# Row sums by transposes, rows from 11 on summed flat, eight hi buffers late, and three resident panels with four rotating banks

### Which function is being tuned?

```python
lambda_max = 1.0 + relu(lambda_)
alpha = (2.0 * lambda_max - 2.0) / lambda_max
beta = 2.0 / lambda_max
Ak = alpha * I + beta * adj
row_sum = Ak.sum(axis=1)
d = power(row_sum, -0.5);  d = where(isinf(d), 0.0, d)
A = d[:, None] * Ak * d[None, :]
out = layernorm(x + A @ x, axis=-1)
```

### What does the change do?

Row sums: four transposes of the folded sums and a reduction on VectorE take the place of four matmuls with a column of ones; where a row has no held block, one partition is transposed and the reduction is left out. Rows from 11 on hold no block (15 blocks on and above the diagonal become flat, and are loaded twice). From step 11 on two slots serve as four more hi buffers. Three panels are resident instead of four, and four banks rotate instead of three; the lags grow by one. The final step takes rows 11 to 15 first. The constants of the number of split halves change. A plain product waits for y only, a split one for its parts too.

```diff
-BANKS = 3
-LAG = 2
+BANKS = 4
+LAG = 3
-RESIDENT = 4
-TURN_LAG = 2
-STATS_LAG = 4
-NORM_LAG = 9
+RESIDENT = 3
+TURN_LAG = 3
+STATS_LAG = 5
+NORM_LAG = 10
+FLAT_FROM = 11
+WIDE_FROM = 11
+WIDE_SLOTS = 2
...
+        if row == np_:
+            again.sort(key=lambda x: (x.r < np_ - RESIDENT - 2, x.r))
...
-            for r in range(np_ - d):
+            for r in range(min(np_ - d, FLAT_FROM)):
...
-        vector = 0.6 * gathers + 2.4 * len(st.sums) + (6.0 if st.ups else 2.7 * self.np_)
-        tensor = 3.41 * products + (2 if st.ups else 0.64 * self.np_)
-        even = int((tensor - vector) / 1.557)
+        vector = 0.6 * gathers + 2.44 * len(st.sums) + (6.2 if st.ups else 2.4 * self.np_)
+        tensor = 3.41 * products + (1 if st.ups else 0.64 * self.np_)
+        even = int((0.97 * tensor - vector) / 1.43)
         if st.t < self.np_ // 2:
-            even = min(even, int((tensor - LOAD_US * loads + 6) / 0.427))
+            even = min(even, int((tensor - LOAD_US * loads + 4) / 0.31))
...
-            forced = [b for x in st.items for b in x.blocks if b.c < st.t]
+            oldest = st.t if st.ups else st.t - 1
+            forced = [b for x in st.items for b in x.blocks if b.c < oldest]
...
+    def hi_buf(self, n):
+        return n % HI_BUFS if n < self.wide_half else (n - self.wide_half) % (HI_BUFS + 2 * WIDE_SLOTS)
...
-                pe.wait_ge(y_ready, b.c + 1)
+                if len(b.halves) < 2:
+                    pe.wait_ge(y_ready, b.c + 1)
...
                 for h, n in b.halves:
+                    pe.wait_ge(y_parts, b.c - SPLIT_FROM + 1)
                     pe.wait_ge(lo_ready, n + 1)
...
+                n = P if held_sums[r] else 1
                 for k in range(K):
-                    mm = pe.matmul(row_ps[:, k:k + 1], part[:, k:W:K], ones[:, :], start=True, stop=True)
+                    mm = pe.transpose(row_ps[:, k * P:k * P + n], part[:n, k:W:K], ident[:n, :n])
...
             def gather(x):
                 if x.resident is None:
+                    if x.before is not None:
+                        dve.wait_ge(gathered, x.before + 1)
...
             def scale(r):
                 dve.wait_ge(row_summed, r + 1)
+                if held_sums[r]:
+                    link(nc.vector.tensor_reduce(row_all[:, :], by_k(row_ps[:, :]), AXIS.X, ALU.add))
+                    row = row_all[:, :]
+                else:
+                    row = row_ps[:, 0:W:P]
```

More of the change, by code:

```diff
@@ L64, in __init__ @@
         self.r, self.blocks = r, blocks
-        self.g = self.bank = self.resident = None
+        self.g = self.before = self.bank = self.resident = None
 class Step:
@@ L172, in number @@
         self.last_lower = {}
-        self.gathers = []
+        self.gathers, self.half_step = [], []
         pos = 0
@@ L195, in number @@
                         e.g = len(self.gathers)
+                        e.before = next((v.g for v in reversed(self.gathers) if v.r == e.r), None)
                         self.gathers.append(e)
@@ L200, in number @@
                         self.products.append(b)
-                        if b.c < st.t:
+                        if b.c < oldest:
                             split = 2
@@ L208, in number @@
                             self.halves.append(2 * b.m + h + 1)
+                            self.half_step.append(st.t)
                         if split:
@@ L218, in number @@
                             self.last_lower[b.r] = e
+        self.wide_half = next(n for n, v in enumerate(self.half_step) if v >= WIDE_FROM)
+        last = {}
+        self.hi_user = []
+        for n in range(len(self.halves)):
+            self.hi_user.append(last.get(self.hi_buf(n)))
+            last[self.hi_buf(n)] = n
         final = self.steps[-1]
@@ L222, in number @@
         for i, x in enumerate(rotating):
-            x.bank = i % 2
+            x.bank = i % (BANKS - 1)
+    def hi_buf(self, n):
+        return n % HI_BUFS if n < self.wide_half else (n - self.wide_half) % (HI_BUFS + 2 * WIDE_SLOTS)
     def bank_free(self, x):
         if x.g >= self.first_final:
-            return max(self.first_final, x.g - 1)
+            return max(self.first_final, x.g - (BANKS - 2))
         return x.g - (BANKS - 1)
@@ L234, in place @@
         free = set(range(SLOTS))
-        self.epi = None
+        self.epi = self.wide = None
+        wide = {b for st in self.steps if st.t >= WIDE_FROM for x in st.items for b in x.blocks}
         late = {b for st in self.steps[-2:] for x in st.items for b in x.blocks}
@@ L245, in place @@
                 free -= set(self.epi)
+            if self.wide is None and b in wide:
+                self.wide = sorted(free, key=freed)[:WIDE_SLOTS]
+                self.wide_before = [last[s] for s in self.wide]
+                free -= set(self.wide)
             s = min(free, key=freed)
@@ L279, in gnn_resnorm @@
     PARTS = max((p[1] + 1 for r, n in flat_of.items() for j in range(n) for p in flat_parts(j, n)), default=1)
+    held_sums = {st.t + 1: len(st.sums) for st in plan.steps}
     sums_to = {st.t + 1: sum(len(v.sums) for v in plan.steps if v.t <= st.t) for st in plan.steps}
@@ L307, in gnn_resnorm @@
         hi = sb("hi", [P, HI_BUFS, HALF], F32R)
-        ones = sb("ones", [P, 1])
         neg_half = sb("neg_half", [P, K])
@@ L318, in gnn_resnorm @@
         flat_all = sb("flat_all", [P, K])
+        row_all = sb("row_all", [P, K])
         base = sb("base", [P, K])
         d_all = sb("d_all", [P, NP * K])
-        d_sq = sb("d_sq", [P, NP * K])
         own = sb("own", [P, NP * K])
@@ L353, in gnn_resnorm @@
         y_ready = sem("y_ready")
+        y_parts = sem("y_parts")
         hi_ready = sem("hi_ready")
@@ L376, in bank, with hi_part @@
             return prod[:, x.bank * 512:(x.bank + 1) * 512]
+        def hi_part(n, dtype=F32R):
+            j = plan.hi_buf(n)
+            if j < HI_BUFS:
+                return hi[:, j, :] if dtype == F32R else hi[:, j, :].bitcast(F32)
+            s, cols = plan.wide[(j - HI_BUFS) // 2], slice(j % 2 * HALF, (j % 2 + 1) * HALF)
+            return slots_r[s][:, cols] if dtype == F32R else slots_r[s][:, cols].bitcast(F32)
         def panel(r):
@@ L384, in turned, with slot_free @@
         def turned(e):
-            return row_ps[:, :] if e % 2 else prod[:, 2 * 512:3 * 512]
+            return row_ps[:, :] if e % 2 else prod[:, (BANKS - 1) * 512:BANKS * 512]
         def wait_load(eng, b):
             eng.wait_ge(slot_loaded[b.slot], 16 * b.round)
+        def slot_free(eng, b):
+            if b.m is not None:
+                eng.wait_ge(multiplied, 2 * b.m + 2)
+            elif b.flat:
+                eng.wait_ge(flat_summed, b.flat_no + 1)
+            else:
+                eng.wait_ge(summed, b.sum_no + 1)
         def own_x(e):
@@ L414, in load_own @@
             def load_own(e, x):
[L415 to L419, removed]
+                slot_free(sp, plan.epi_before[e // K])
                 sp.dma_start(own_x(e), x_rows[x.r * P:(x.r + 1) * P, :]).then_inc(xe_loaded[e], 16)
@@ L467, in product @@
                         cols = slice(k * D, (k + 1) * D)
-                        hi_k = hi[:, n % HI_BUFS, j * W:(j + 1) * W]
+                        hi_k = hi_part(n)[:, j * W:(j + 1) * W]
                         pe.matmul(bank(x), y_hi[:, q, cols], hi_k, start=(begins and done == 1), stop=False,
@@ L478, in row_sums @@
                 pe.wait_ge(folded, r + 1)
+                if r == 0:
+                    pe.wait_ge(ident_set, 1)
+                n = P if held_sums[r] else 1
                 for k in range(K):
-                    mm = pe.matmul(row_ps[:, k:k + 1], part[:, k:W:K], ones[:, :], start=True, stop=True)
+                    mm = pe.transpose(row_ps[:, k * P:k * P + n], part[:n, k:W:K], ident[:n, :n])
                 mm.then_inc(row_summed, 1)
@@ L489, in turn @@
                 if e == 0:
-                    pe.wait_ge(ident_set, 1)
                     pe.wait_ge(gathered, plan.first_final)
@@ L522, in link @@
                 dve.wait_ge(dve_chain, link_count[0])
-            link(nc.vector.memset(ones[:, :], 1.0))
             dve.wait_ge(lam_loaded, 16)
@@ L548, in split_lo @@
                     nc.vector.tensor_tensor(slots_r[b.slot][:, cols], slots[b.slot][:, cols],
-                                            hi[:, n % HI_BUFS, :].bitcast(F32), ALU.subtract).then_inc(lo_ready, 1)
+                                            hi_part(n, F32), ALU.subtract).then_inc(lo_ready, 1)
             def gather(x):
                 if x.resident is None:
+                    if x.before is not None:
+                        dve.wait_ge(gathered, x.before + 1)
                     dve.wait_ge(multiplied, 2 * x.blocks[-1].m + 2)
@@ L559, in gather_to, with low_row @@
                     gather_count[0] += 1
+            def low_row(r):
+                x = plan.last_lower[r]
+                if x.resident is None:
+                    gather_to(x.g + 1)
```

(54 more changed lines are left out.)

### What does the profiler show before the change?

The page is one execution under the profiler, slowest core; times in us unless marked ns, Lnnn a source line. Parts: engine busy times, 40 slices in busy tenths (PEclk is TensorE's granted clock), DMA queues, the critical chain, the costliest instruction groups (busy, mean ns, idle before and its releaser), DMA issues.

```text
span 989.9 us, 8187 instructions
## 1 busy us (share of the span) xinstructions
PE 852.6 (86%) x2760; PEld 519.8 (53%) x2760; DVE 647.4 (65%) x915; ACT 443.6 (45%) x521; POOL 121.8 (12%) x124
## 2 busy tenths in 40 slices
PE   0087797897997989998998999999999989989995
PEld 0032342343453555565665666656656667567773
DVE  0411521413325777978878798897778877798995
ACT  6442043051341827465464645343322445467773
POOL 3000000000000000000000000000000000963442
PEclk9999999999999999999999999999999999999998
DMA  8999999999999999999999999897978829957961
GB/s 362 420 420 420 419 420 419 420 419 421 403 421 419 394 422 404 421 381 420 370 415 356 393 376 377 318 355 268 354 285 308 335 110 387 405 218 313 356 261 42
DMA packets 54328, 357.05 MB, mean 361 GB/s; under 512 B 6160, under 2 KB 6160, under 8 KB 12304
## 3 DMA queue, kind: packets, MB, share of 16 engines
q1 hardware_dynamic: 54288, 356.54, 90.2%
HBM read 352.32 MB, written 4.19 MB: 360 GB/s over the span
## 4 chain that ended last, share of the span: by engine, by line
PE 53%; DMA 24%; DVE 15%; issue 3%; ACT 3%; SPq 1%; POOL 0%; ACTq 0%; POOLq 0%; DVEq 0%
DMA slot<-adj_dram 19%; PE prod L457 16%; PE resident L457 9%; PE prod L469 7%; PE prod L471 6%; PE prod L473 6%; DMA slot<-flat_dram 5%; DVE slot_r L548 5%; DVE part L542 3%; DVE part L541 3%; PE row_ps L480 3%; PE resident L469 2%; PE resident L471 2%; PE resident L473 2%; ACT slot L734 1%
## 5 line engine op out<-in xcount | busy, mean ns | idle before, releaser
L727 ACT ACTIVATE hi<-slot 128x1024 fp32r<-128x1024 f32 x260 | 270.5, 1055 | 311.4 <-DMA slot<-adj_dram 151.3
L548 DVE TENSOR_TENSOR slot_r<-slot,hi 128x1024 fp32r<-128x1024 f32 x260 | 317.3, 1245 | 74.1 <-ACT hi L727 73.3
L457 PE MATMUL prod<-slot,y 128*128 128x512 f32 x720 | 331.4, 598 | 32.1 <-DMA slot<-adj_dram 27.6
L734 ACT ACTIVATE slot<-slot 128x2048 f32<-128x2048 f32 (+3 forms) x96 | 141.8, 1478 | 198.7 <-DMA slot<-flat_dram 198.4
L457 PEld LDWEIGHTS prod<-slot,y 128*128 128x128 f32 x720 | 134.8, 191 | 177.3 <-issue 167.9
L469 PE MATMUL prod<-hi,y_hi 128*128 128x512 f32 x408 | 196.8, 482 | 14.9 <-DVE slot_r L548 14.6
L554 DVE TENSOR_TENSOR acc<-acc,prod 128x512 f32<-128x512 f32 x167 | 113.5, 682 | 98.9 <-PE prod L457 89.6
L471 PE MATMUL prod<-slot_r,y_hi 128*128 128x512 f32 x408 | 160.9, 394 | 0.0
L473 PE MATMUL prod<-hi,y_lo 128*128 128x512 f32 x408 | 160.0, 392 | 0.0
L457 PE MATMUL resident<-slot,y 128*128 128x512 f32 x288 | 133.7, 598 | 14.8 <-DMA slot<-adj_dram 14.8
L469 PEld LDWEIGHTS prod<-hi,y_hi 128*128 128x128 f32 x408 | 77.2, 189 | 59.7 <-issue 34.3
(11 more groups left out here) (61 smaller groups left out, 415.4 us busy)
## 6 DMA issues: line engine op xcount, KB each, us to landing
slot<-adj_dram SPq DMA_DIRECT2D x256, 1024.0 KB, 10.7
slot<-flat_dram SPq DMA_DIRECT2D x72, 1024.0 KB, 12.6
xin<-x_dram SPq DMA_DIRECT2D x16, 256.0 KB, 5.2
slot<-x_dram SPq DMA_DIRECT2D x16, 256.0 KB, 6.5
out_dram<-slot SPq DMA_DIRECT2D x16, 256.0 KB, 8.8
lam_sb<-lam_dram SPq DMA_DIRECT2D x1, 0.5 KB, 3.0
```

The lines of the kernel that those rows point to most:

```text
L457: mm = pe.matmul(bank(x), y[:, p, k * D:(k + 1) * D], slots[b.slot][:, k * W:(k + 1) * W], start=(begins and done == 1), stop=(last and do ...
L548: nc.vector.tensor_tensor(slots_r[b.slot][:, cols], slots[b.slot][:, cols], hi[:, n % HI_BUFS, :].bitcast(F32), ALU.subtract).then_inc(lo_ ...
L727: nc.scalar.activation(hi[:, n % HI_BUFS, :], slots[b.slot][:, h * HALF:(h + 1) * HALF], ACT.Copy).then_inc(hi_ready, 1)
L734: ins = nc.scalar.activation(part_of, part_of, ACT.Copy, accum_out=flat_sum[:, b.r, k, j:j + 1])
```

### How long did it take before?

| what | value |
|---|---|
| device time, median | 991.91 us |
| the profiled execution: its time, its span | 991.68 us, 989.9 us |
| TensorE, VectorE, ScalarE busy | 86%, 65%, 45% |
| mean DMA rate, HBM read | 361 GB/s, 352.32 MB |
| loads of `adj` blocks, flat loads | 256, 72 |
| 200 to 250 us: TensorE busy, VectorE busy, DMA share | 43.92 us, 12.84 us, 1.01 |
| 400 to 450 us: the same | 46.49 us, 41.08 us, 0.98 |
| 600 to 650 us: the same | 48.50 us, 44.12 us, 0.91 |
| 750 to 800 us: the same | 50.00 us, 40.44 us, 0.71 |
| 850 to 900 us: the same | 44.90 us, 44.78 us, 0.77 |
| 950 to 990 us: the same | 28.41 us, 26.93 us, 0.26 |
| gather additions of VectorE (L554) | 167 of 0.682 us |
| flat sums of ScalarE (L734) | 96 instructions, 141.8 us |

### Faster or slower?

New time over old: 1.0065, so slower.

| | before | after |
|---|---|---|
| device time, median of 12 runs | 992.94 us | 999.58 us |
| ratio after / before, 95% interval | | 1.0065 [1.0052, 1.0077] |
| profiled execution: time, span | 991.68, 989.9 us | 1000.55, 998.4 us |

The change made the kernel 0.65% slower. First come parts 1 and 2 of the page of the kernel after: busy us and share of each engine, then the DMA share in tenths and GB/s in 40 slices of 25 us.

What follows compares the result with a forecast made beforehand. Loads set the pace until about 450 us, TensorE is the bound behind it. 992 less 11, 5 and 8 us gave about 968, taken as 972 us since gains seldom add up fully; 8 times in 10 between 956 and 991.

Steps and rivals of the forecast that it cites:

- eight hi buffers late: Second half, behind about 450 us: eight hi buffers, with fourth bank and even final stage, cut TensorE's waits by 8 us.
- the way to the other side: Added loads come late behind fewer free slots, TensorE waits: 37 us less 24 us gained, about 1,004 us; slower 0.12.
- The DMA time that I set against the added loads: Between 600 and 990 us: 15 added 1 MB loads take 37 us of DMA time, against about 65 us free.
- The row sums by transposes: Second half: four transposes hold TensorE 0.47 us where eight matmuls held it 1.64 us; ten rows give about 11 us.
- the half I counted: Behind about 450 us, where TensorE is the bound, busy for 46 to 50 us of each 50.
- the first half, of which I had said that it stays: Until about 450 us: DMA share near 1.0, loads set the pace, no change expected.
- The flat rows and the added halves: Second half: rows 11 to 15 free VectorE; 20 us left pay 16 more split halves, saving TensorE 5 us.
- Hi buffers, banks and even final stage: Second half: eight hi buffers, fourth bank and even final stage take 8 us of TensorE's waits, after a discount.
- a third of TensorE's 30 us of waits for low parts: Between 250 and 880 us: waits on VectorE's low parts, 14.7 and 15.3 us; perhaps a third goes, 8 us after discount.

### Why was the prediction wrong?

**The main cause.** I forecast 972 us and 20 us of gain; 999.58 us came, 6.6 us of loss. The reason is one condition: the two slots for the four late hi buffers were taken out of the rotation at the first held block that is due at step 11, which is loaded in step 7, instead of at step 11. In steps 7 to 9 twelve of 17 slots hold blocks, so 3 slots were left to load ahead instead of 5. TensorE was busy for 155.7 us of the 180.4 us of these steps; with that one condition mended they took 160.3 us, 150.5 of them busy, and the time fell from 999.58 to 974.67 us. The kernel before with two of its slots withheld from step 7 to step 11 rose from 995.08 to 1029.75 us, and with one from 993.47 to 1007.38 us. With the early reservation kept, but two fewer blocks held, the time was 978.31 us. So the slots left to rotate are the cause, shown in both directions and by a third way.

**The step that failed.** It was "eight hi buffers late" read as a cost that falls late. The prediction counted the buffers' gain on waits (part of 8 us) and gave their two slots no term of their own. Only the way to the other side named fewer free slots, and it put them with the 15 added loads in the late stretch, at 1,004 us. The price was near, the place was wrong: from step 11 on no time was lost (steps 11 to 15 took 258 against 266 us), and the kernel with the slots taken late makes the same 343 loads in 974.67 us. The code held the answer, in lines that the diff above leaves out: the line that reserves slots for the final step asks for blocks without a sum (`b.sum_no is None`), the new line below it (`if self.wide is None and b in wide:`) does not, and blocks with a sum are loaded steps ahead of their product. The DMA time that I set against the added loads was misread too: the DMA shares of the kernel before leave about 91 us free between 600 and 990 us, 62 of them before 950 us, and not 65. The outcome doesn't hang on it.

**Why so dear.** In the trace a load into a freed slot took 4.7 to 5.6 us, its high part 1.07 us, its low part 1.24 us and the product about 3 us, a loop of 10 us in the chain of waits. A split product needs about 3.3 us of TensorE, so by this estimate a slot has to come free three or four products ahead of its next use. In the plan it was 4.7 to 4.8 products in steps 7 to 9 before the change, and 3.6, 3.1 and 2.9 after. The profile puts TensorE's gaps down to the low parts of VectorE, which TensorE waited for; VectorE waited for ScalarE, and ScalarE for the load, 81.3 us in these steps against 42.5 us with the condition mended.

**The row sums by transposes: right in the mechanism, and not only in the half I counted.** I gave them 11 us over ten rows. Alone in the kernel before they brought 14.4 us (978.38 against 992.81 us). Four transposes take 0.47 us in the chain where eight instructions with ones took 1.64 us. Of the gain 4.3 us were there by the end of step 5 (435.0 instead of 439.3 us), in the first half, of which I had said that it stays; the rest, some 10 us, came behind it. The reduction on VectorE took 0.69 us a row, 0.5 us less than TensorE saved, and did not undo the gain. The Trainium skill, "TensorE: Matmul & The Clock Gate", Part 4 (PE-mode transpose), describes the transpose as a matmul with an identity, of about 275 ns for 128 x 128 in bf16 in one kernel's context, whose result lands in PSUM. The trace comes close: in fp32 the transposes here took 283 ns each at the median (kernel after, 400 to 700 us).

**The flat rows and the added halves: 5 us forecast, about 1 us measured, inside the noise.** With rows 11 to 15 held again (and no late hi buffers) the kernel took 977.87 us, with them flat 976.47 us. The additions do leave VectorE, but nine products move with them from steps 11 to 14 into the last step, whose 90 halves keep VectorE busy for almost all of it (125 of 130 us from 840 to 970 us): steps 10 to 14 took 145.9 instead of 178.7 us, and the last step 164.6 instead of 133.6 us. With 76 halves in the last step it took 160.4 instead of 163.4 us.

**Hi buffers, banks and even final stage: 8 us forecast, nothing shown.** Without the late hi buffers the kernel took 976.47 us, with them (slots taken late) 974.67 us, which the intervals don't separate. Three resident panels with four banks and the longer lags cost about 3 us (974.67 against 971.74 us), and again the intervals overlap. With one wait for all parts of y put back the kernel took 976.21 us, 1.5 us more, inside the noise. The new order of the final step was not tried alone. I took a third of TensorE's 30 us of waits for low parts to vanish. In the kernel with the slots taken late they are still there; its lines of TensorE between 250 and 880 us:

```profile
L507 PE MATMUL prod<-hi,y_hi 128*128 128x512 f32 x300 | 144.4, 481 | 12.3 <-DVE slot_r L587 11.8
...
L507 PE MATMUL resident<-hi,y_hi 128*128 128x512 f32 x74 | 36.2, 489 | 12.2 <-DVE slot_r L587 12.2
...
L507 PE MATMUL prod<-slot_r,y_hi 128*128 128x512 f32 x64 | 28.5, 445 | 7.0 <-DVE slot_r L587 7.0
```

That is 31.5 us in these three lines (the last one is the four late buffers), against 30.0 us in the kernel before; with the slots taken early it was 47.9 us. No third of them vanished.

**The account.** Against the kernel before, the mended kernel gains about 19 us (ratio 0.9808 of 992.94 us). Some 14 of them are the transposes, if they bring here what they brought alone in the kernel before; in the mended kernel only those of rows 0 to 10 were taken back, and they were worth 7.6 us (982.26 against 974.67 us). The other 5 come from the flat rows, the late buffers, the counts of halves, the order of the final step and the separate waits for y, less 3 for the panels. How those 5 divide stays open; none of the single tests is clear of its interval. The early slots then take 25 us. The sum of the prediction without that term, 968 or 972 us, is near the 974.67 us of the mended kernel, and that is in part luck: the transposes brought more than I gave them, and the other two terms little or nothing.

### What carries over to other kernels?

When a change takes buffers out of a rotation, ask at which load it takes effect, not at which step they are used: a block that is loaded ahead and held pulls the reservation forward with it. Count the buffers that are left to rotate after those that hold something, and set them against the loop of load, preparation and product in the chain; here, in the kernel before, the first slot less cost 14 us and the second about 21. And when a wait names an engine that got less busy, follow that engine's own wait one step further before it is called the bound.

### What was not expected of the hardware?

Here a gap cost TensorE more than its length. In the kernel after, TensorE was idle for 4.21 us up to 523.82 us; its matmuls then started at the old pace, and from 524.82 us took 0.63 us instead of 0.39 us until 528 us (timeline, TensorE):

```profile
519.21 0.40 PE L511 MATMUL prod<-hi,y_lo 128*128 128x512 f32 x1
523.82 0.47 PE L507 MATMUL resident<-hi,y_hi 128*128 128x512 f32 x1 [4.21 <-DVE slot_r L587]
524.13 0.39 PE L509 MATMUL resident<-slot_r,y_hi 128*128 128x512 f32 x1
...
524.82 0.63 PE L509 MATMUL resident<-slot_r,y_hi 128*128 128x512 f32 x1
525.25 0.63 PE L511 MATMUL resident<-hi,y_lo 128*128 128x512 f32 x1
```

From one start to the next that is 0.43 us instead of 0.23 us. The granted clock of this stretch was 0.50, the lower of the two levels, 1.2 instead of 2.4 GHz. Over steps 7 to 9 the granted clock was 0.96 after the change, 0.99 before it and 0.98 in the mended kernel. The Trainium skill, "TensorE: Matmul & The Clock Gate", Part 1 (The HAM clock gate), says that the clock follows how busy TensorE has recently been. The trace agrees in this place, where the fall came behind 4.21 us without a matmul. An estimate from the granted clocks: 0.04 of 180.4 us less 0.01 of 161.1 us, so at most 5 to 6 us of the 19.3 us that steps 7 to 9 lost are the clock's. The falls of the clock come with the gaps, so they are taken here as a result of them; no run separates the two.
